# Four graph layers on one core: one-hot matmuls by node block replaced by segmented scans along the edges

## What was changed

Partition p now holds the 1612 consecutive edges from 1612 p on, so the edges of one node lie along the free dimension. Chunks of 26 columns are gathered, into one ring of 4 chunks (104 columns) in all four layers. VectorE copies or multiplies a chunk into a buffer with the features outside and the 26 edges inside, and one `tensor_tensor_scan` over all features makes the running sums; a zero in `keeps` ends a node's run. In the attention layers a max scan goes ahead, and `keeps` holds the factor by which each new maximum rescales the running sum. ScalarE copies the running sums back to edge order, and SyncE stores them to DRAM. At the end of a layer the sums that go over from one partition to the next are added to one row of each partition, and 49 more indirect DMAs fetch the row at which each node's run ends (in the plain layers at the start of the node layer). Visits, the tables for them, the PSUM sums, the transposes of scores and the backward max scan are gone. The degree counts by one-hot matmuls stay for `src`, and a second count for `dst` runs beside the first layer's gathers.

```diff
-G = -(-(T + NB - 1) // P)
-V = G * P
-CH = 16
+CH = 26
+CHUNKS = T // CH
 SLOTS = 4
+TURNS = CHUNKS // SLOTS
...
+        def lists(act, idx_c, idx, taken, chunk_ready, c):
+            s = c % SLOTS
+            if c >= SLOTS:
+                act.wait_ge(taken, c - SLOTS + 1)
+            nc.scalar.copy(idx_c[:, s], idx[:, c * CH:(c + 1) * CH]).then_inc(chunk_ready, 1)
+
+        def gathers(pool, rows, row, idx_c, table, gathered, chunk_ready, one):
+            def chunk(i, s):
+                want = held(pool, i * SLOTS + s + 1)
+                pool.wait_ge(one, 1)
+                pool.wait_ge(chunk_ready, want)
+                for k in range(CH):
+                    pool.indirect_dma_start(rows[:, s * CH + k, 0:row], None, table, bass.IndirectOffsetOnAxis(idx_c[:, s, k:k + 1], 0))\
+                        .then_inc(gathered[s], 16)
...
-                        def hots(c, s, n):
-                            if not (isinstance(c, int) and c < SLOTS):
-                                dve.wait_ge(summed, c - SLOTS + 2)
-                            nc.vector.tensor_tensor(hot[:, s * CH:s * CH + n], away.unsqueeze(1).broadcast_to([P, n, P]),
-                                                    along(neg_tl[:, bass.ds(c * CH, n)], P), ALU.is_equal).then_inc(hot_ready, 1)
...
-                                for k in range(end if s == SLOTS - 1 else CH):
-                                    ins = add_visit(acc, at[k], hot[:, s * CH + k], places[:, bass.ds(place[k], D + 1)])
-                                ins.then_inc(summed, 1)
...
+                        for c in range(CHUNKS):                      # gather_sum, VectorE
+                            s, u = c % SLOTS, c % 2
+                            if first and c + HSLOTS < CHUNKS:
+                                dve.wait_ge(counted, c + 1)
+                                one_hots(c + HSLOTS, hot_ready)
+                            dve.wait_ge(gathered[s], 16 * CH * (c // SLOTS + 1))
+                            if c >= 2:
+                                dve.wait_ge(back_ready, c - 1)
+                            nc.vector.tensor_copy(msg[:, u], rows[:, s * CH:(s + 1) * CH, :].rearrange("p k f -> p f k")).then_inc(taken, 1)
...
+                            nc.vector.tensor_tensor_scan(flat, keeps[:, u].rearrange("p f k -> p (f k)"), flat, 0.0, ALU.mult, ALU.add)\
+                                .then_inc(scanned, 1)
+                            if more and 0 <= c - SLOTS < 2 * PIECES:
+                                more.vector(dve, c - SLOTS)
...
+                            u = c % 2                                # SyncE
+                            sp.wait_ge(back_ready, c + 1)
+                            sp.dma_start(places[:, c * CH:(c + 1) * CH, :], back[:, u]).then_inc(stored[u], 16)
...
+                            for h in range(heads):                   # attend, VectorE
+                                last = nc.vector.tensor_tensor_scan(best[:, u, h, 1:1 + CH], mneg16[:, here], score[:, h], best[:, u, h, 0:1], ALU.add, ALU.max)
+                                chain.on(last)
...
+                                nc.vector.tensor_tensor(msg[:, u].rearrange("p (h d) k -> p h d k", h=heads),
+                                                        fetched[:, :, 0:sums].rearrange("p k (h d) -> p h d k", h=heads),
+                                                        prob.unsqueeze(2).broadcast_to([P, heads, part, CH]), ALU.mult).then_inc(taken, 1)
...
+                        for b in range(NB):                          # attend, GpSimd, after the last gather
+                            pool.indirect_dma_start(agg[:, b, 0:wide], None, prefix, bass.IndirectOffsetOnAxis(endrow[:, b:b + 1], 0))\
+                                .then_inc(sums_in[b // BPB], 16)
...
+                        for b in range(NB):                          # node_layer, GpSimd, ahead of the scatter
+                            pool.indirect_dma_start(agg[:, b, 0:D], None, prefix0, bass.IndirectOffsetOnAxis(endrow[:, b:b + 1], 0))\
+                                .then_inc(sums_in[b // BPB], 16)
...
-                   target_rows("l1", R, 1, nodes1, spread1, 2, True), store_table2, room=rows0)
+                   target_rows("l1", R, 1, nodes1, spread1, 4, True), store_table2)
```

More of the change, by code:

```diff
@@ L652, in _ @@
-                    count(3)
+                    pe.wait_ge(zero_ready, 1)
+                    nc.tensor.matmul(deg_ps[:], zeros16[:], zeros16[:, 0:NB], start=True, stop=True, skip_group_check=True)
+                    for c in range(CHUNKS):
+                        pe.wait_ge(hot_ready, 2 * (c + 1))
+                        count_hots(c, deg_ps[:], counted)
         serial = itertools.count()
@@ L683, in add_visit @@
[L683 to L693 removed]
         def empty_spreads(tsb):
[L697 removed]
+            zero = tsb("zero", [P, T])
@@ L846, in gather_sum @@
-        def gather_sum(tag, table, weights, func, beside=None, empty=None, degrees=None, early=None):
+            return Beside(sync_first, sync, sync_end, vector_first, vector)
+        def lists(act, idx_c, idx, taken, chunk_ready, c):
[8 more added lines that the diff above has]
+                pool.wait_ge(chunk_ready, want)
+                for k in range(CH):
+                    pool.indirect_dma_start(rows[:, s * CH + k, 0:row], None, table, bass.IndirectOffsetOnAxis(idx_c[:, s, k:k + 1], 0))\
+                        .then_inc(gathered[s], 16)
+            for s in range(SLOTS):
+                chunk(0, s)
+            with pool.Fori(1, TURNS) as i:
+                for s in range(SLOTS):
+                    chunk(i, s)
+            for c in range(TURNS * SLOTS, CHUNKS):
+                chunk(TURNS, c - TURNS * SLOTS)
@@ L851, in gather_sum @@
+        def gather_sum(tag, table, weights, func, beside=None, empty=None, first=False):
             with ExitStack() as st:
                 tsb, tps = fresh(nc, st)
-                side = tps(f"side_{tag}", [P, BANK])
-                away = side[:, 2 * P:3 * P]
+                side = tps(f"side_{tag}", [P, BANK]) if beside else None
                 more = beside(tsb, side) if beside else None
-                empty_sync, empty_vector = empty(tsb) if empty else (None, None)
-                fetched = EARLY if early else 0
@@ L864, in gather_sum @@
-                gathered = early_in if early else [sem(f"gathered_{tag}_{s}") for s in range(SLOTS)]
-                rates = early(tsb, rows, acc) if early else None
-                hot_ready = sem(f"hot_ready_{tag}")
-                summed = sem(f"summed_{tag}")
-                kept = sem(f"kept_{tag}")
-                one = sem(f"one_{tag}")
-                warm = tsb(f"warm_{tag}", [P, 2])
-                if degrees:
+                msg = tsb(f"msg_{tag}", [P, 2, D, CH])
+                keeps = tsb(f"keeps_{tag}", [P, 2, D, CH], BF16)
@@ new lines, in gather_sum @@
+                back = tsb(f"back_{tag}", [P, 2, CH, D])
+                warm = tsb(f"warm_{tag}", [P, 2])
+                into_t = tsb(f"into_t_{tag}", [D, P])
+                carry_t = tsb(f"carry_t_{tag}", [D, P])
+                fix = tsb(f"fix_{tag}", [P, D])
+                tail_ps = tps(f"tail_ps_{tag}", [D, P])
+                carry_ps = tps(f"carry_ps_{tag}", [P, D])
+                chunk_ready = sem(f"chunk_ready_{tag}")
+                gathered = [sem(f"gathered_{tag}_{s}") for s in range(SLOTS)]
@@ new lines, in gather_sum @@
+                fix_in = sem(f"fix_in_{tag}")
+                fix_ready = sem(f"fix_ready_{tag}")
+                fix_out = sem(f"fix_out_{tag}")
+                masks_ready = sem(f"masks_ready_{tag}")
+                chain = Count(sem(f"sum_chain_{tag}"))
+                places = prefix0[0:EP].rearrange("(p j) f -> p j f", p=P)
+                if first:
+                    shift_i = tsb("shift_d", [P, T], I32)
+                    same_f = tsb("same_f", [P, T])
+                    diag = tsb("diag", [P, 2, P])
+                    whole_row = tsb("whole_row", [P, P])
+                    length = tsb("length", [P, 1])
+                    flags = tsb("flags", [P, 2])
+                    total = tsb("total", [P, NB])
@@ new lines, in _ @@
+                        for c in range(SLOTS):
+                            lists(act, idx_c, src_i, taken, chunk_ready, c)
+                        if first:
+                            act.wait_ge(parts, 1)
+                            nc.scalar.copy(lo16[:], part_i[:]).then_inc(halves, 1)
+                            nc.scalar.copy(hi16[:], shift_i[:]).then_inc(halves, 1)
+                            act.wait_ge(masks_ready, 1)
+                        act.wait_ge(keeps_clear, 1)
+                        keep_masks(0)
@@ new lines, in _ @@
+                        keep_masks(1)
+                        for c in range(CHUNKS):
+                            u = c % 2
+                            if c + SLOTS < CHUNKS:
```

(64 more changed lines are left out.)

1359 lines of the change are left out of this document (435 added, 924 removed).

## The computation

```python
# layer 0: messages scaled by the degrees, then a small MLP with gelu
msg = x[edge_src] * norm[:, None]
agg = jax.ops.segment_sum(msg, edge_dst, num_segments=N)
# layer 1: one attention head; the projection depends on the edge's type
e = jax.nn.relu(jnp.sum(z2 * aw, axis=1))
m = jax.ops.segment_max(e, dst, num_segments=N)
ex = jnp.exp(e - m[dst])
denom = jax.ops.segment_sum(ex, dst, num_segments=N)
h_out = jax.ops.segment_sum((ex / denom[dst])[:, None] * z_s, dst, num_segments=N)
# layer 2: plain sum of x[src], then a small MLP with relu
neigh = jax.ops.segment_sum(feat[src], dst, num_segments=N_NODES)
# layer 3: four heads; each edge adds a score from its own 64 attributes
logits = jax.nn.leaky_relu(w_k[src] + w_q[dst] + w_e, negative_slope=0.01)
ex = jnp.exp(logits - seg_max[dst])
out = jax.ops.segment_sum(hn[src] * (ex / denom[dst])[:, :, None], dst, num_segments=n)
# every layer: x = layernorm(x + layer(x))
```

## Where the time went without the edit

| | |
|---|---|
| median of 3 runs | 10878.95 us |
| profiled execution, its own time | 10906.91 us |
| its span on the core | 10905.1 us |
| GpSimd (POOL) busy | 6282.8 us, 58% |
| TensorE (PE) busy | 3660.9 us, 34%, granted clock 0.505 |
| VectorE (DVE) busy | 3262.1 us, 30% |
| ScalarE (ACT) busy | 229.0 us, 2% |
| software DMA queue (gathers) | 12.1% of 16 engines |
| hardware DMA queue | 4.1% of 16 engines |

### Its profile

How to read it: one execution, slowest core, us unless ns; L and a number is a source line. 1 busy time by engine, 2 the same in 40 slices (tenths; PEclk the granted TensorE clock), 3 DMA queues, 4 the chain that set the end, 5 groups by cost and what they waited for, 6 DMA issues and landing times. The chain is left out here.

```text
span 10905.1 us, 57806 instructions
## 1 busy us (share of the span) xinstructions
PE 3660.9 (34%) x16690; PEld 3419.1 (31%) x16690; DVE 3262.1 (30%) x3849; ACT 229.0 (2%) x792; POOL 6282.8 (58%) x6584
## 2 busy tenths in 40 slices
PE   6433333336122233333413333333512222333333
PEld 5333333335122233332313333333412222333333
DVE  6210110013311122121234454454532222333323
ACT  0000000002000000000000000000000000000000
POOL 4566666664654466665456666666464444666552
PEclk6555555555555555555555555555555555555555
DMA  3311111112111111111121121222131111111111
GB/s 39 76 23 23 23 23 23 23 23 73 39 19 19 18 23 23 22 22 20 16 50 44 48 52 47 47 50 47 34 52 21 20 20 22 27 26 28 24 26 18
DMA packets 333038, 347.73 MB, mean 32 GB/s; under 512 B 181431, under 2 KB 210563, under 8 KB 326053
## 3 DMA queue, kind: packets, MB, share of 16 engines
q0 software_dynamic: 209952, 220.30, 12.1%
q1 hardware_dynamic: 122879, 124.48, 4.1%
HBM read 304.50 MB, written 40.66 MB: 32 GB/s over the span
## 5 line engine op out<-in xcount | busy, mean ns | idle before, releaser
L1159 POOL DMA_INDIRECT rows_a<-table,idx_c_a x1612 | 1538.8, 955 | 1277.1 <-ACT idx_c_a L1126 795.6
L1159 POOL DMA_INDIRECT rows<-table,idx_c_a x1612 | 1545.1, 959 | 1130.4 <-ACT idx_c_a L1126 648.5
L685 PE MATMUL acc_a<-msg_a,hot_a 128*128 x6640 | 1554.7, 415 | 1625.5 <-issue 1427.8
L924 POOL DMA_INDIRECT rows_l<-table,idx_c_l x1612 | 1525.1, 946 | 885.0 <-issue 489.8
L685 PEld LDWEIGHTS acc_a<-msg_a,hot_a 128*128 128x128 f32 x6640 | 1480.1, 327 | 1686.2 <-issue 1686.0
L924 POOL DMA_INDIRECT rows<-table,idx_c_l x1548 | 1461.6, 944 | 918.2 <-issue 468.5
L953 DVE TENSOR_TENSOR hot_l<-side_l,neg_tl 128x2048 f32<-128x2048 f32 x208 | 470.8, 2282 | 3120.6 <-remote 3019.5
L685 PE MATMUL acc_l<-rows_l,hot_l 128*128 x3320 | 767.0, 387 | 1580.2 <-issue 1497.2
L685 PEld LDWEIGHTS acc_l<-rows_l,hot_l 128*128 128x128 f32 x3320 | 766.5, 322 | 1581.4 <-issue 1580.9
L685 PE MATMUL acc_l<-rows,hot_l 128*128 x3320 | 765.1, 389 | 1412.7 <-issue 1384.1
L685 PEld LDWEIGHTS acc_l<-rows,hot_l 128*128 128x128 f32 x3320 | 763.6, 323 | 1415.0 <-issue 1414.7
(11 more groups left out here) (292 smaller groups left out, 2506.7 us busy)
## 6 DMA issues: line engine op xcount, KB each, us to landing
feat<-edge_attr SPq DMA_DIRECT2D x50, 1031.2 KB
rows<-table,idx_c_a POOLq DMA_INDIRECT x1612
rows_l<-table,idx_c_l POOLq DMA_INDIRECT x1612
rows_a<-table,idx_c_a POOLq DMA_INDIRECT x1612
rows<-table,idx_c_l POOLq DMA_INDIRECT x1548
table<-stage SPq DMA_DIRECT2D x49, 260.0 KB
spread<-zero SPq DMA_DIRECT2D x12, 832.0 KB
hot_a<-spread SPq DMA_DIRECT2D x2, 3328.0 KB
```

The costliest lines, as they stand in the source:

```text
L685: return nc.tensor.matmul(acc[:, bass.ds(at, row.shape[-1])], hot, row, start=False, stop=True, skip_group_check=True)
L924: pool.indirect_dma_start(rows[:, half * BODY + s * CH + k, 0:D], None, table, bass.IndirectOffsetOnAxis(idx_c[:, s, k:k + 1], 0))\
L1159: pool.indirect_dma_start(rows[:, u, k, 0:row], None, table, bass.IndirectOffsetOnAxis(idx_c[:, u, k:k + 1], 0)).then_inc(gathered[u], 16)
```

## A guess before measuring

The prediction took GpSimd's gather rate to bound all four stretches once waits for row buffers went: 8084 us, plus 250 for the start, 710 for gaps and end, and 20 of stall, about 9060 us, between 8900 and 9350.

## Timing with the edit

The kernel now needs 7.2% less time.

The kernel takes 10092.65 us after the change (median of 9 runs, 10076.88 to 10125.96), beside 10875.88 us before (median of 10, 10835.11 to 10908.36): a ratio of 0.9281 (0.9263 to 0.93), 783 us less. The profiled execution has a span of 10102.0 us (10905.1 before, 803 less). The forecast was 9060 us, 8900 to 9350. So the direction was right and the gain less than half of what was forecast.

What follows compares the result with a forecast made beforehand.

Steps and rivals of the forecast that it cites:

- The waits go away because TensorE's visits leave GpSimd's path: Gather stretches, 2246 to 2815 us before: excess over 2021 is waiting for row buffers TensorE's visits and 48-tile groups return late.
- VectorE's new work, which had to be shorter than GpSimd's chunk: Per chunk of 26 columns: VectorE needs about 13 us in attention layers, 25 in the third, below GpSimd's 32.6.
- A gather costs 0.944 us and 0.310 us of issue, so 1612 need 2021 us if nothing holds GpSimd: Each layer's stretch of gathers on GpSimd: 1612 gathers at that rate take 2021 us.
- the forecast 8084: All four stretches of gathers together, set by GpSimd's rate: 4 x 2021 = 8084 us.
- If nothing holds GpSimd up: Condition on the 2021 us per layer: once the waits for row buffers are gone, GpSimd's own rate sets all four stretches.
- All else, 980 us: Time outside the four stretches' 8084 us: start 250, gaps and end with additions 710, stall 20.
- The start: Start up to the first gather: about 250 us, 298 before, as visit tables and 64 early gathers go.
- the gaps: Between stretches, with the end: 572 us before, about 830 with fetches and fix, less some 120 of draining visits: 710.
- the 20 us of stall in the second layer: Second layer's start: its target rows take VectorE about 130 us, and a short stall adds some 20 us.
- the 49 fetches more in each and the fix: Around each layer: 49 fetches, about 61 us, half hidden in node layers; store, carry and fix chain, about 20 us.
- The other side, a chunk of 45 us on VectorE: Rival: VectorE's chunk takes 45 us and sets the pace, about 12100 us in all; slower by over 1% given 0.06.

## Afterwards

### Why the gain was 783 us and not 1800

**The waits go away because TensorE's visits leave GpSimd's path: right, and the main cause of the gain.** GpSimd's waits for index lists were 2289 us before (2046 of them between gathers) and 20 after. With 15 of 16 visits and the loads of their addresses left out of three layers of the old kernel, and nothing else changed, the waits in those layers fell from 1839 to 254 us and the kernel took 9695.95 us in place of 10846.66. Why the visits were late the forecast didn't say, and the gathers themselves have a part in it: in a kernel with nothing but gathers and matmuls, 839 matmuls ran in 2240 us beside the gathers, mostly 2.80 us apart, and 7221 in the 242 us after them. The old kernel's slow visits had matmuls 2.8 or 2.1 us apart as well. VectorE's new work, which had to be shorter than GpSimd's chunk, is: 433.78 us busy in the 1900 us from 3000 on make some 8.7 us in a chunk of 37.9 us in the second layer (13 forecast), and 782.54 in 1200 make 23 of 36 us in the third (25 forecast). A scan of 1690 or 1768 elements takes 3.76 us on average (4.1 forecast), a product or copy 1.6 to 3.4 (2 forecast).

**A gather costs 0.944 us and 0.310 us of issue, so 1612 need 2021 us if nothing holds GpSimd: wrong, and the step that failed.** Both numbers are true of most gathers in the trace of before, but they aren't a pace that GpSimd keeps. The same loop of 1612 gathers in a kernel of its own, with no other engine at work, took 2227 us, 1.38 us a gather: 190 at 1.25 us, and 1.40 us on average from there on. With 64 rows to a gather in place of 128 it took 2238, so between these two sizes the cost lies in the number of these instructions and not in the rows. Four times 2227 are 8908 us, 824 more than the forecast 8084: this alone is most of the miss.

The trace of before couldn't show it in its durations, since GpSimd never ran long without a wait. In the third layer it went 48 gathers at 1.25 us and then waited; its timeline (start, duration; idle in brackets):

```profile
6051.59 0.94 POOL L924 DMA_INDIRECT rows_l<-table,idx_c_l  x1 [0.30 <-issue]
6052.84 0.95 POOL L924 DMA_INDIRECT rows_l<-table,idx_c_l  x1 [0.30 <-issue]
6062.59 0.94 POOL L924 DMA_INDIRECT rows_l<-table,idx_c_l  x1 [8.80 <-ACT idx_c_l L897]
6063.84 0.94 POOL L924 DMA_INDIRECT rows_l<-table,idx_c_l  x1 [0.30 <-issue]
```

48 gathers and the wait, which lengthens one interval by 8.5 us, are 48 x 1.249 + 8.5 = 68.5 us, 1.427 us each, against the 1.40 that the stream keeps alone. By this estimate only some 1.3 us of each wait of 8.8 us could be won (68.5 less 48 x 1.400), and the 29 us that a fast start gives; the rest would have come as slower gathers. That is why the plain layers, which had 602 us of waits between their gathers (317 and 285), gained next to nothing: the third layer 80 us, and the first, which has 64 gathers more in it now, ends 30 us sooner. The attention layers stood at 1.66 and 1.75 us a gather and gained 322 and 435 us.

**If nothing holds GpSimd up: it is held up, by VectorE's new operations.** A scan and a product with both inputs in SBUF stop the indirect DMA beside them, to 0.74 us behind the scan's end. In one chunk of the second layer this is (3.20 - 0.94) + (4.06 - 0.94) = 5.4 us for 26 gathers; the average is 5.5 us there and 5.9 in the fourth layer. But a held gather does for the stream what a wait does: outside the held ones all intervals in the third layer were 1.25 us. At 1.400 us 1612 gathers take 243 us more than at 1.249, so by an estimate only what the holds (durations over 0.944 us) and waits come to beyond 243 us lengthens a stretch, and the fast start of 29 us that the loop by itself has is then missing. In the second layer the holds are 340 us: 97 + 29 = 126 above that loop, and 125 were measured. In the fourth they are 368: 154, and 152 measured. In the first they are 260, with 20 of waits: 66, and 64 measured. In the third they are 208 us, and cost nothing. The forecast had nothing for this term. With the scan's factor in PSUM the kernel took 9839.95 us, and with VectorE's large operations cut to one feature 9833.27, 253 and 259 us less; by the ratios to the kernel before, measured on the same occasion, it is 236 and 238.

**All else, 980 us: 859.5.** The start took 223 us (250 forecast); the gaps 207, 118 and 194 and the end 118, 637 together (710 forecast), and the 20 us of stall in the second layer aren't seen as a wait. So what came in around the layers, the 49 fetches more in each and the fix among it, cost less than forecast; this gave back 120 us.

Summed by stretches: 9060 + 824 (the stream's own pace) + 334 (what the four stretches took above it: 64, 125, -8 and 152) - 120 (all else) = 10098, beside the span of 10102. Of the first layer's 64 us the causes are estimated and not shown one by one: the one-hot comparisons of the second degree count hold gathers there too, and no run left them out. Its stretch took 2281 us with the scan's factor in PSUM and 2255 with VectorE's large operations cut down, with 132 and 133 us of waits for index lists in it. The other side, a chunk of 45 us on VectorE, didn't come about.

Not settled: what makes the 1.40 us, and whether GpSimd's 1.40 and TensorE's 2.80 beside it, which is twice that, have one cause. In the loop by itself each gather's last packet ended 1.02 to 1.30 us behind its instruction, for all 1612, so a queue of transfers that slowly fills isn't seen.

### What to carry to other kernels

The most frequent duration of an instruction isn't the pace of a long stream of it. Where an engine waits at regular intervals, take as the bound of a stretch without waits a stretch that has had none for some hundreds of instructions, or run the loop by itself, before the waits are counted as gain. Before waits are traded for two-input work on VectorE beside indirect DMAs, put one input in PSUM; and where the number of gathers sets the pace, look for fewer of them: halving the rows of each saved nothing here. And where TensorE works beside a long stream of gathers, look at how far apart its matmuls are.

### What the runs showed of the hardware that wasn't expected

- A stream of indirect DMAs of 128 rows starts at 1.25 us each and goes over to 1.40 us on average after 190; a wait or a hold gives the faster pace back for a while. After pauses of 18.6 and 19.9 us between two such streams the slow pace came with the 107th and the 118th gather, after one of 242 us with the 186th. 64 rows to a gather take as long.
- Beside such a stream, and nothing else, TensorE's matmuls were mostly 2.80 us apart: 839 in 2240 us, and 7221 in the 242 us after the last gather. ScalarE wasn't slowed beside it: 650 copies of 1.58 us with 21 us of idle time between them in all.
- No indirect DMA began and ended inside a VectorE scan or product with both inputs in SBUF in the second layer (none in 50 of each), but they did with one in PSUM (106 in 53 scans); one that had begun before, or with the scan, ended within its first 1 us. The plain copy of 1664 elements held them as well (none in 61). By the Trainium skill, "SBUF — State Buffer", section "Who interferes with whom", a `tensor_tensor` with both inputs in SBUF contends with GpSimd's reads, and these holds fit that rule, a scan's too. The same passage tells of a probe in which `tensor_tensor` didn't stall a DMA; here it did: a gather that met such a product took 3.20 us in place of 0.94.
- A hold isn't a cost by its length: in the changed kernel's third layer the gathers' durations hold 208 us over 0.944 us each, and its stretch took 2219.5 us, less than the 2227 of the same loop by itself.
- In the old kernel's third layer TensorE's matmuls were 2.8 us apart 344 times and 2.1 us 157 times, with addresses from a table, and 324 and 157 times with constant addresses.
